# Spreading small reciprocal roots with one-hot products in a recurrent mixer, with reordered TensorE work, and f16 attention projections

## The edit

- The squares of q are now summed to one row per head (8 small f32 products, laid out by token block, behind the fifth projection tile). Root and reciprocal work on 128 x 128 numbers. The reciprocal is split in two f16 halves, and 16 f16 products with one-hots (`spread`) bring it to the channels, from where VectorE multiplies it out of PSUM.
- The gate is regrouped: `(g - 1) * v` and `q * g` are made ahead of the root.
- The second turn of `y` stands behind the MLP's first block; the squares of the second norm are spread between ScalarE's copies; for segment 1 the residual and the norm come earlier; the last segment's MLP products go by block of the hidden width. Two of three groups of idle products go, and the third is halved from 50 to 25.
- The attention's projections become three f16 passes. ScalarE copies the values, and their bias is added once at the end by GpSimd. The turned output of a head goes through the key scores' slots, one step earlier, and the value products stand between the two pairs of scores of a step.
- In PEER, some conversions and products of the first steps are placed at other steps.

```diff
-                      (0, 0): 1, (0, 1): 1, (0, 2): 1, (0, 3): 1}
+                      (0, 3): 2, (0, 4): 2}
...
-                LATES = {(-3, 1): 1, (-3, 2): 2, (-3, 3): 1, (-3, 5): 1, (-3, 6): 2, (-3, 7): 2, (-2, 1): 1, (-2, 2): 2,
-                         (-2, 3): 1, (-2, 5): 1, (-2, 6): 2, (-2, 7): 2, (-1, 0): 1, (-1, 1): 1, (-1, 2): 1, (-1, 4): 1,
-                         (-1, 6): 1, (-1, 7): 1}
+                LATES = {(-3, 5): 2, (-3, 6): 2, (-3, 7): 2, (-2, 1): 2, (-2, 2): 2, (-2, 3): 1, (-2, 5): 2, (-2, 6): 2,
+                         (-2, 7): 2, (-1, 0): 1, (-1, 1): 1, (-1, 2): 1, (-1, 4): 1, (-1, 6): 2, (-1, 7): 1}
...
+                            if SPLIT_KEYS and t >= 0:
+                                odd_low(t, g)
...
+        HG = P // GT
+        RS = 16.0
+        heads = c.sb("heads", [P, DH, HG])
+        spread = c.sb("spread", [P, GT, DH, P], F16)
+        rs, ri = c.sb("rs", [P, P]), c.sb("ri", [P, P])
+        rip = c.sb("rip", [P, 2, P], F16)
...
+        RMS_AT = 4
+        ring = []
+        for e in range(-2, NS + 2):
+            for m in range(TILES_P):
+                ring += [("proj", e, m)] if runs(e + 1) else []
+                ring += [("rms", e, 0)] if runs(e) and m == RMS_AT else []
+            ring += [("wide", e, hh) for hh in range(DH) if runs(e)]
+            ring += [("fc", e, m) for m in range(MF) if runs(e - 1)]
...
+                def squares(n):
+
+                    free(("rms", n, 0))
+                    pe.wait_ge(qq_ready, n + 1)
+                    for hh in range(DH):
+                        for j in range(GT):
+                            mm = pe.matmul(psR[HG * j:HG * (j + 1), place(("rms", n, 0)), 0:P], heads[:, hh, :],
+                                           qq[:, hh, j * P:(j + 1) * P], start=(hh == 0), stop=(hh == DH - 1),
+                                           tile_position=(0, HG * j))
+                    mm.then_inc(filled, 1)
+
+                def widen(n):
+
+                    pe.wait_ge(ri_ready, n + 1)
+                    if n == 0:
+                        pe.wait_ge(spread_made, 2 * GT + 1)
+                    for hh in range(DH):
+                        free(("wide", n, hh))
+                        for j in range(GT):
+                            for part in range(2):
+                                mm = pe.matmul(psR[:, place(("wide", n, hh)), j * P:(j + 1) * P], spread[:, j, hh, :],
+                                               rip[:, part, :], start=(part == 0), stop=(part == 1))
+                        mm.then_inc(filled, 1)
 
                 def mlp(n, tiles):
...
+                def last_mlp():
+
+                    wait_count(pe, mlp_added, NS - 1)
+                    for odd in range(2):
+                        for m in range(MF):
+                            pe.wait_ge(hid_parts, MF * (NS - 1) + m + 1)
+                            for t in (odd, odd + 2):
+                                for e, (hpart, wpart) in enumerate(PASSES):
+                                    mm = pe.matmul(psM[:, t // 2, (t % 2) * D:(t % 2 + 1) * D],
+                                                   hidp[:, hpart, m, t * P:(t + 1) * P], wpp[:, wpart, m, :],
+                                                   start=(m == 0 and e == 0), stop=(m == MF - 1 and e == 2))
+                    mm.then_inc(mlp_done, 1)
...
-                                    mm = pe.matmul(psR[:, at % PR, :], wip[:, wpart, hh, m * P:(m + 1) * P],
+                                    mm = pe.matmul(psR[:, place(("proj", n, m)), :], wip[:, wpart, hh, m * P:(m + 1) * P],
                                                    h1p[:, hpart, hh, :], start=(hh == 0 and e == 0),
                                                    stop=(hh == DH - 1 and e == 2))
                             mm.then_inc(filled, 1)
+                            if m == RMS_AT and runs(n):
+                                squares(n)
+                    elif runs(n):
+                        squares(n)
                     if runs(n + 2):
 
                         pe.wait_ge(y_ready, n + 3)
                         turn(y, turns_h1(n), 0)
-                    if runs(n):
-
-                        pe.wait_ge(qq_ready, n + 1)
-                        for hh in range(DH):
-                            at = rms_base(n) + hh
-                            wait_count(pe, emptied, at - PR + 1)
-                            pe.matmul(psR[:, at % PR, :], heads[:], qq[:, hh, :], start=True, stop=True
-                                      ).then_inc(filled, 1)
+                    if runs(n) and runs(n + 1):
+                        widen(n)
+
+                    if n - 2 != NS - 1:
+                        mlp(n - 2, (0,))
...
-                    mlp(n - 2, (0, 1))
+                    if n - 2 == NS - 1:
+                        last_mlp()
+                        return
+                    mlp(n - 2, (1,))
                     if runs(n - 1):
 
-                        if n == 1:
-                            keep_running(pe, psM[:, 0, :], ident16, 14)
...
+                    if runs(n) and not runs(n + 1):
+                        widen(n)
...
+                def root_squares(n):
+
+                    act.wait_ge(filled, fills(("rms", n, 0)))
+                    wait_count(act, ri_ready, n)
+                    act.activation(rs[:], psR[:, place(("rms", n, 0)), 0:P], ACT.Sqrt, bias=q_eps[:]).then_inc(emptied, 1)
...
+                EARLY_SQUARES = {2: (0, 0), 3: (1, 1), 4: (2, 3)}
+                LATE_SQUARES = {6: (0, 0), 7: (1, 2), 8: (3, 3)}
+
                 def step(n, k):
+                    at = EARLY_SQUARES if n == 1 else LATE_SQUARES
+                    if n in (NS - 1, NS):
+                        act.activation(warm[:, one(n - NS + 1)], r_eps[:], ACT.Sqrt)
...
+                            if runs(n - 1) and m in at:
+                                mean_square(n - 1, range(at[m][0], at[m][1] + 1))
+                            if m == RMS_AT and runs(n):
+                                root_squares(n)
+                                if n == 1:
+                                    second_root(0)
+                    elif runs(n - 1):
+                        if runs(n):
+                            root_squares(n)
                         mean_square(n - 1)
...
-                    if n == NS - 1:
+                    ends = n in (1, NS - 1)
+                    if ends:
...
+                    dve.wait_ge(emptied, copies(("rms", n, 0)))
+                    wait_count(dve, wide_used, DH * n)
+                    dve.reciprocal(ri[:], rs[:])
+                    dve.drain()
+                    dve.tensor_scalar(rip[:, 0, :], ri[:], RS, None, ALU.mult)
+                    dve.drain()
+                    dve.scalar_tensor_tensor(out=rip[:, 1, :], in0=ri[:], scalar=RS, in1=rip[:, 0, :],
+                                             op0=ALU.mult, op1=ALU.subtract).then_inc(ri_ready, 1)
...
+                    dve.wait_ge(emptied, copies(("proj", n - 1, TILES_P - 1)))
+                    dve.scalar_tensor_tensor(out=ratio[:], in0=g, scalar=1.0, in1=v, op0=ALU.subtract, op1=ALU.mult)
+                    dve.tensor_tensor(q, q, g, ALU.mult)
+                    dve.drain()
                     dve.tensor_tensor(acc[:], acc[:], q, ALU.mult)
-                    if n < NS - 1:
+                    if not ends:
                         late_part(n)
-                        dve.drain()
-
-                    dve.wait_ge(emptied, rms_base(n) + 2)
-                    dve.reciprocal(rq[:], rq[:])
                     dve.drain()
-                    dve.tensor_tensor(acc[:], acc[:], rq[:], ALU.mult)
+
+                    for hh in range(DH):
+                        dve.wait_ge(filled, fills(("wide", n, hh)))
+                        dve.tensor_tensor(acc[:, hh, :], acc[:, hh, :], psR[:, place(("wide", n, hh)), :], ALU.mult
+                                          ).then_inc(wide_used, 1)
                     dve.drain()
-                    dve.tensor_tensor(acc[:], acc[:], v, ALU.subtract)
-                    dve.drain()
-                    dve.tensor_tensor(acc[:], acc[:], g, ALU.mult)
-                    dve.drain()
 
                     wait_count(dve, attn_done, n)
-                    dve.tensor_tensor(mixed[:], acc[:], v, ALU.add).then_inc(mixed_ready, 1)
+                    dve.tensor_tensor(mixed[:], acc[:], ratio[:], ALU.subtract).then_inc(mixed_ready, 1)
...
+                    def low_turned(g):
+
+                        for half in range(2):
+                            cols = slice(2 * half * P, 2 * (half + 1) * P)
+                            dve.wait_ge(turn_high, 2 * g + half + 1)
+                            dve.tensor_tensor(yT[:, g % 2, 1, :, cols], psT[:, half, :].rearrange("p (h n) -> p h n", h=DH),
...
-                                mm = pe.matmul(psR[:, g % 2, m, :], wqk_sb[:, hh, cols], yT[:, g % 2, hh, :],
```

(92 more changed lines are left out.)

112 lines of the change are left out of this document (66 added, 46 removed).

## What the kernel has to compute

```python
h1 = norm1_w * rms(x, 1e-6)
q, k, v, a, g = split(h1 @ in_proj_w.T, 5)       # 16 heads of 16
q = q * rsqrt(mean(q * q over each head) + eps)
k = tanh(k); a = clip(sigmoid(a + 2), 0.6, 0.9995); u = k * v
# in chunks of 64: prefix = cumprod(a); acc = cumsum(u / max(prefix, 1e-6))
# memory = prefix * (state + acc)
y = sigmoid(g) * (q * memory) + (1 - sigmoid(g)) * v
x = x + (y @ out_proj_w.T) / sqrt(2)
h2 = norm2_w * rms(x, 1e-6)
x = x + (silu(h2 @ fc_w.T) @ proj_w.T) / sqrt(2)

q, k, v = x @ wq + bq, x @ wk + bk, x @ wv + bv  # attention
out = softmax(q k^T / sqrt(16)) v @ wo.T + bo
```

## The kernel as it stood

| | us |
|---|---|
| median of 3 runs | 2400.21 (2382.82 to 2410.23) |
| profiled execution, time | 2404.92 |
| its span on the slowest core | 2403.2 |
| TensorE matmul busy | 2194.9 (91%) |
| VectorE busy | 2051.5 (85%) |
| ScalarE busy | 1479.0 (62%) |
| GpSimd busy | 1228.4 (51%) |

### Profiler output for the unedited kernel

How to read it: one execution, slowest core, us unless ns; L and a number is a source line. 1 busy time by engine, 2 the same in 40 slices (tenths; PEclk the granted TensorE clock), 3 DMA queues, 4 the chain that set the end, 5 groups by cost and what they waited for, 6 DMA issues and landing times. The chain is left out here.

```text
span 2403.2 us, 76447 instructions; the slowest of 8 cores (2372.6 to 2403.2 us)
## 1 busy us (share of the span) xinstructions
PE 2194.9 (91%) x31246; PEld 1623.1 (68%) x31246; DVE 2051.5 (85%) x6584; ACT 1479.0 (62%) x2442; POOL 1228.4 (51%) x1270
## 2 busy tenths in 40 slices
PE   4689999999999999889999986999999979879997
PEld 3478888888888889634555654888888854342323
DVE  7789999999999999759888847899999987759864
ACT  3677777777777776545545543677777761026781
POOL 2387777777777777212334342387887810001110
PEclk6899999999999999989888987999999999988998
DMA  8531000000000000210000008300000030021100
GB/s 219 149 116 77 7 8 7 10 7 7 8 7 7 7 11 19 67 50 1 1 1 1 1 1 234 114 16 16 16 12 16 14 89 1 17 63 23 25 10 10
DMA packets 77124, 88.07 MB, mean 37 GB/s; under 512 B 38262, under 2 KB 59494, under 8 KB 75366
## 3 DMA queue, kind: packets, MB, share of 16 engines
q1 hardware_dynamic: 76262, 82.34, 11.6%
q10 hardware_dynamic: 512, 0.85, 0.1%
HBM read 54.71 MB, written 28.31 MB: 35 GB/s over the span
## 5 line engine op out<-in xcount | busy, mean ns | idle before, releaser
L655 POOL TENSOR_SCALAR peer0b_left<-peer0b_iota,peer0b_ixT 128x128 f16<-128x128 f16 x480 | 411.7, 876 | 59.7 <-PE peer0b_psA L837 59.7
L817 PE MATMUL peer0b_psX<-peer_keyout,peer0b_GP 128*128 128x256 f16 x3072 | 377.5, 273 | 7.7 <-POOL peer0b_GP L662 4.5
L776 PE MATMUL peer0b_psO<-peer_yTp,peer_keyin 128*128 128x128 f16 x5760 | 362.0, 219 | 0.8 <-ACT peer0b_prod L909 0.8
L776 PEld LDWEIGHTS peer0b_psO<-peer_yTp,peer_keyin 128*128 128x128 f16 x5760 | 331.9, 98 | 19.4 <-issue 0.9
L817 PEld LDWEIGHTS peer0b_psX<-peer_keyout,peer0b_GP 128*128 128x128 f16 x3072 | 290.2, 98 | 40.0 <-DVE peer0b_GP L1021 5.5
L655 POOL TENSOR_SCALAR peer1b_left<-peer1b_iota,peer1b_ixT 128x128 f16<-128x128 f16 x224 | 193.0, 880 | 28.6 <-PE peer1b_psA L837 28.6
L903 ACT ACTIVATE peer0b_psO<-peer0b_psO 128x512 f32<-128x512 f32 x240 | 139.7, 582 | 94.8 <-PE peer0b_psO L776 93.7
L817 PE MATMUL peer1b_psX<-peer_keyout,peer1b_GP 128*128 128x256 f16 x1536 | 189.5, 275 | 4.1 <-DVE peer1b_GP L1021 4.1
L2570 ACT ACTIVATE attb_pt<-attb_psE 128x512 f32<-128x512 f32 x256 | 132.5, 604 | 53.3 <-PE attb_psE L2516 52.8
L2603 DVE TENSOR_REDUCE attb_mx<-attb_psA 128x1 f32<-128x1024 f32 x128 | 151.7, 1220 | 13.7 <-PE attb_psA L2503 12.4
L817 PEld LDWEIGHTS peer1b_psX<-peer_keyout,peer1b_GP 128*128 128x128 f16 x1536 | 146.5, 99 | 22.2 <-DVE peer1b_GP L1021 5.8
(11 more groups left out here) (461 smaller groups left out, 5131.4 us busy)
## 6 DMA issues: line engine op xcount, KB each, us to landing
peer_yTp<-yT_scratch SPq DMA_DIRECT2D x48, 128.0 KB, 2.1
o_scratch<-peer1b_prod SPq DMA_DIRECT2D x24, 256.0 KB, 2.1
peer1b_raw_out<-o_scratch SPq DMA_DIRECT2D x24, 256.0 KB, 2.8
all_x<-in_x SPq DMA_DIRECT2D x4, 1024.0 KB, 14.6
peer0a_raw<-in_key_inT SPq DMA_DIRECT2D x16, 256.0 KB, 4.9
yT_scratch<-peer0a_yTh SPq DMA_DIRECT2D x16, 256.0 KB, 5.3
peer0b_raw_out<-in_key_out SPq DMA_DIRECT2D x16, 256.0 KB, 3.4
o_scratch<-peer0b_prod SPq DMA_DIRECT2D x16, 256.0 KB, 2.5
```

The costliest lines, as they stand in the source:

```text
L655: ins = pool.tensor_scalar(left[:, 1, n, :], iota128[:], ixT[:, v % 2, n:n + 1], None, ALU.is_equal)
L776: mm = pe.matmul(bank(t, g)[:, j * P:(j + 1) * P], keyin[:, kp, at:at + P], yTp[:, t % RT, yp, h, :], start=(j == 0 and h == 0 and n == 0) ...
L817: mm = pe.matmul(psX[:, t % 2, 0:D], GP[:, g % RING, gp, j * P:(j + 1) * P], keyout[:, kp, jj * D:(jj + 1) * D], start=(jj == 0 and n == 0 ...
```

## A guess before measuring

The prediction took TensorE to bound the mixer's middle and attention projections, VectorE the mixer's start, end and the heads. Terms summed to 42 us, less some 5 us for the clock, giving 2363 us, range 2338 to 2388.

## On the chip

Run time went down by 1.1%.

| | before | after |
|---|---|---|
| median of 20 runs, us | 2393.57 (2381.33 to 2632.07) | 2363.1 (2350.55 to 2649.01) |
| ratio, with its 95% interval | | 0.9885 (0.9855 to 0.9916) |

What follows compares the result with a forecast made beforehand.

Steps and rivals of the forecast that it cites:

- The middle is TensorE's: Mixer's six middle segments: TensorE bounds them, so about 5.5 us less VectorE work per segment gains only 3 us in all.
- The start of the mixer: Mixer's first two segments: VectorE's chain sets the time; 11 us less in the first, 4 us in the second.
- The step that failed: Mixer's first segment: root made under the projections, so VectorE's 6.70 us wait for it goes; part of the 11 us.
- The end of the mixer: Mixer's last segment: 6 us from the shorter gate, 5 us from products by block and preloaded tables.
- The attention's projections: Attention's projections, TensorE work end to end: three passes instead of four, less 3 us given back at the start, leave 5 us.
- The heads: Attention's heads: VectorE's maxima bound the time; the turned output no longer takes their slot, giving 8 us over 16 heads.
- PEER: PEER blocks: the change there was left at zero gain.
- The 5 us that I took off for the clock: Whole kernel: of the 42 us sum, the clock was expected to take back some 5 us.

## Afterwards

### Why 2363 us came out, though the gain was smaller and several terms were off

**The main cause of the gain is the end of the mixer, and not its middle.** The changed mixer alone took 365.6 to 366.9 us on four cores instead of 384.6 us, 18 of some 28 to 31 us, with the rest of the kernel as it was (the whole time came to 0.9922 of the old kernel's, 0.9863 to 0.9982). By the out projections of core 6, 5.5 us of the 18.3 us are won up to the second, 0.3 us from there to the seventh, 1.3 us up to the eighth and last, and 11.1 us behind it. There TensorE paused for VectorE and GpSimd and ran slower behind the pauses, and the shorter chain of VectorE and the last products by block take most of that away. The rest of the kernel's gain is 6.9 us where the second PEER block starts and 6.3 us in the attention's projections. Two runs tell what acts there. In the old kernel, a reciprocal cut to 128 of its 1024 columns made the mixer 11 us shorter, 10 us of it behind the seventh out projection. In the new one, the last MLP products put back by token tile brought back a pause of 3.55 us and made it 5.2 us longer. The two are not to be added up, as both include what the last 96 products gain from the clock.

**The number was met with luck.** 2363 us is 37 us (1.5%) less than the 2400.21 us that the forecast started from. Over 20 runs the old kernel took 2393.57 us, and the gain is 27.5 us by the ratio (1.15%), 20 to 35 us by its interval. So the forecast gain was too large, and the start was 6.6 us too high.

**The middle is TensorE's: right, with its small term still too large.** The forecast was that TensorE bounds the six middle segments and that 5.5 us less on VectorE bring 3 us in all. On core 6 the spacing of the out projections went from 42.56 to 42.30 us, with TensorE busy for 40.9 and 40.8 us of it, and from the second to the seventh it was 210.2 us and is 209.9 us. So even the 3 us were too many. VectorE's busy time fell by 3.0 us per segment, not by 5.5 us. Busy times alone would not settle the bound, as VectorE was busy for 39.2 of 42.55 us before. The short reciprocal does: it took 5.6 us per segment from VectorE, and the same stretch took 212.5 us (why it took 2.3 us more stays open). The clock points the same way: on core 4 of the old kernel, at a granted clock of 0.81, the out projections came up to 51.2 us apart, while VectorE had 10 of 50 us to spare.

**The start of the mixer: the term was oversized.** I counted 11 us in the first and 4 us in the second segment. On core 6 the first out projection came 6.3 us earlier (42.7 instead of 49.0 us after the first projection), the second 5.5 us, so of 15 us 5.5 were there. The step that failed took the root's wait as gone. It was moved: VectorE works in order, and the reciprocal now stands ahead of the scans, where it waited 4.13 us. With the reciprocal behind the scans in this segment and 6 idle products instead of 25, the first out projection came after 37.6 us, 5.1 us earlier, and the mixer took 362.6 us, 3.7 us less. And the one-hots have a price that I left out: between PEER and the first projection 1.8 us were added, with the changed mixer alone too. GpSimd makes them there while VectorE computes its row statistics. That this is the price is read from the timeline; no run takes the one-hots away. Its timeline and VectorE's in the new kernel, core 6:

```profile
1019.70 0.41 POOL L1777 TENSOR_SCALAR_AFFINE_SELECT mix_spread<-mix_spread 128x256 f16<-128x256 f16 x1
...
1019.26 0.41 DVE L143 TENSOR_TENSOR mix_rows_w<-mix_rstd 128x32 f32<-128x32 f32 x1
1019.75 0.41 DVE L145 TENSOR_TENSOR mix_rows_w<-mix_rows_w 128x32 f32<-128x32 f32 x1
...
1023.25 0.19 DVE L143 TENSOR_TENSOR mix_t<-mix_scale 128x32 f32<-128x32 f32 x1
```

The 128x32 operations take 0.41 us while GpSimd works and 0.19 us after. The Trainium skill, in "VectorE: DVE Perf Modes", section "Two Vector instructions with no wait between them", has VectorE read through a second SBUF interface, shared with GpSimd, for operations with two SBUF tensor inputs and for others in a two-port mode. The trace agrees for the ones with two tensor inputs. The one-input L147 slowed as well (0.39 instead of 0.18 us), which fits if it runs in such a mode; no row shows the mode.

**The end of the mixer: right in size, but one row was misread and the clock was left out.** I counted 6 us for the shorter gate and 5 us for products by block and preloaded tables. From the last out projection to the end of the last product it took 48.3 us and takes 37.2 us on core 6, 11.1 us less, and 1.3 us more were won between the last two out projections. The 5 us leaned on a wait of 6.52 us of VectorE at 1,417.77 us on core 4, taken for the wait for the last MLP products. It is the wait for the segment before; for the last ones VectorE waits 24.44 us, until 1,444.93 us. What the order by block took away is TensorE's pause of 3.55 us ahead of them, so that this term came near is luck in part. In the old kernel TensorE on core 6 paused three times here: 2.60 us for VectorE's gate (1.46 us now, and earlier), 2.91 us for the normed rows (0.89 us now) and 3.55 us for GpSimd's halves (none now). The products behind each pause ran slower: 5.12 instead of 3.62 us, 5.04 instead of 3.44 us, and 13.24 instead of 10.64 us. Those 5.7 us are nearly half of the 12.4 us. The window of the last 96 products had a granted clock of 0.81 before and has 1.00. Putting the 3.55 us pause back alone made them 12.32 us on the six cores that were at 1.00 ahead of it. But the clock does not hang on these pauses alone. On cores 0 and 2 of the old kernel the 96 products took 10.65 us behind the same pause. With the changed mixer alone they took 12.78 us on four cores, at 0.81 and with no pause ahead of them.

**The attention's projections: right.** I counted 5 us, with 3 us given back at the start, and 6.3 us came (4.5 us on core 6). A group went from 7.76 to 6.09 us by three f16 passes for an f32 product (3.60 to 2.75 us), and only 1.3 us were given back at the start. No run changed the attention alone; this is read from the two traces. The Trainium skill, in "FP8 and Floating Point Precision", section "TensorE Precision Notes", gives true f32 four passes through the array; the ratio of 2.75 to 3.60 us, 0.76, agrees with three for four.

**The heads: wrong by all of the 8 us.** I read VectorE's row maxima as the bound, since it was busy for 130.3 of 150 us, and its idle time as what the change gives back. The heads went from 198.2 to 198.7 us. With maxima over half of the scores, 0.69 instead of 1.22 us each, ten heads still took 110 us and VectorE idled for 50.6 us of them. So its idle time was time in which it waited for others, and what took one wait away lengthened another: 12.7 instead of 6.7 us for scores in 110 us. TensorE showed busy for 98.45 of 100 us before and 94.25 us after. Whether TensorE's products alone or their exchange with ScalarE's 0.60 us exponentials set the 11 us a head stays open.

**PEER: wrong, it was not zero.** The stretch from the mixer to the first product with key_out of the second PEER block went from 114.5 to 107.6 us. With PEER's schedule alone changed it was 107.0 to 108.7 us on four cores. TensorE had waited 4.06 to 7.88 us for rows from memory there, depending on the core, and waits 0 to 0.89 us now that score products stand ahead (0 to 1.04 us with the schedule alone). The forecast rested on no row of this stretch.

The terms came to 42 us, and the stretches to 31.3 us. The forecast had 9.5 us too much at the mixer's start, 2.7 us in its middle, 8.5 us in the heads and 1.8 us for the one-hots. It had 6.9 us too little in PEER, 1.4 us at the mixer's end and 1.3 us in the projections, and 2.1 us were won in stretches that it did not touch. The 5 us that I took off for the clock brought the sum nearer, but not for their reason: at the mixer's end the clock gave back 5.7 us. The stretches are taken from cores whose granted clock was 1.00 in the mixer's middle, so they could not show a loss to the clock there. Whether that is what lies between their 31.3 us and the 27.5 us of the ratio stays open.

### What to carry to other kernels

When a small result is made early, look at what stands behind its wait in the same engine's order: the wait for the first root cost 4.13 us, until the scans went ahead of it. An engine's busy share does not make it the bound; half of the suspected work taken out tells it in one run (maxima of 0.69 instead of 1.22 us, and ten heads still took 110 us). At a stage's end take out TensorE's pauses even when they are short: with 6.7 us of pauses went 5.7 us of slower products on core 6 (for one, 13.24 us that now take 10.64 us), though not every core had run slower behind them. Before trusting a number that came true, compare the gain, and from the same start: here 2363 us was met with a gain of 27.5 us instead of 37 us.

### What the runs showed of the hardware that was not expected

The same pause does not always cost the clock. Before the last 96 products of the old order, TensorE paused 3.55 us on every core. These products then took 10.65 us on cores 0 and 2 of the kernel before and 13.24 to 13.56 us on cores 1, 3, 6 and 7. In the kernel after with the old order put back they took 12.32 us on six cores and 14.09 us on the two whose granted clock was 0.81 already ahead of the pause. TensorE's timeline of the kernel before, core 0 and then core 1:

```profile
1427.76 10.65 PE L1802 MATMUL mix_psM<-mix_wpp,mix_hidp 128*128 128x256 f16 x96 [3.55 <-POOL mix_hidp L1769]
```

```profile
1429.34 13.56 PE L1802 MATMUL mix_psM<-mix_wpp,mix_hidp 128*128 128x256 f16 x96 [3.55 <-POOL mix_hidp L1769]
```

In the kernel before, cores 4 and 5 had a granted clock of 0.81 through the mixer's middle, and their mixer took 410.8 and 411.6 us instead of 384.6 us. That lies between the lower level (1.2 GHz) and the upper (2.4 GHz), and stayed there for some 160 us (1,149 to 1,308 us). The Trainium skill, in "TensorE: Matmul & The Clock Gate", section "Seeing it yourself", tells of a limiter that takes a whole die to 13/16, which is 0.8125. The figure agrees, but cores 6 and 7 of the same die stood at 1.00 (2.4 GHz) meanwhile. The measurement decides: here two cores of a die had it without the other two.
